# First attention loads issued before the stage hand-over, into tiles laid over dead ones, in a two-layer kernel on eight cores

## The edit

The tiles of stage at are laid in another order, so that the four key, four value, two query and two residual buffers and the mask lie over other tiles of cc. The sync queue no longer starts stage at with `cc_over`: it waits for the last output projection and the last gated rows of cc (last readers and writers of what lies under the buffers), and for the stores of the rows that it reads; then it issues the mask, two tiles of queries and residual rows and four of keys and values, and only then goes through `cc_over`. TensorE starts stage at with `stage_over(T_, "cc")` in place of `cc_over`: the ends of TensorE, VectorE and ScalarE in cc, without the stores. VectorE and ScalarE keep `cc_over`.

```diff
     at_es = contextlib.ExitStack()
-    mask_t = sb(at_es, "mask", 384, F32)
-    qb_t = pair(at_es, "qb", 1024)
+    h_t = pair(at_es, "h", 4096)
+    y4_t = sb(at_es, "y4", 1024, F32)
     kr_t = [sb(at_es, f"kr{i}", 1024) for i in range(4)]
     vr_t = [sb(at_es, f"vr{i}", 1024) for i in range(4)]
+    qb_t = pair(at_es, "qb", 1024)
     x3c_t = pair(at_es, "x3c", 1024)
+    mask_t = sb(at_es, "mask", 384, F32)
...
-    y4_t = sb(at_es, "y4", 1024, F32)
...
-    h_t = pair(at_es, "h", 4096)
...
     def at_sync(Y):
         pe, ve = PE["at"], VE["at"]
+        Y.wait_ge(*PE["cc"]("OP", NT - 1, 1))
+        Y.wait_ge(*VE["cc"]("og", NT - 1))
+        Y.wait_ge(*VE["cc"]("oss", NT - 1))
+        Y.dma_start(out=mask_t, in_=d_mask).then_inc(*ld_mask.done())
+
+        def queries(a): ...    # one dma_start into qb_t[a % 2]
+        def resid(a): ...      # one dma_start into x3c_t[a % 2]
+        def keys(kc): ...      # dma_starts into kr_t[kc % 4], vr_t[kc % 4]
+
+        Y.wait_ge(*st_q1(1))
+        for c in (0, 1):
+            Y.wait_ge(*st_x3[c](c))
+            queries(c)
+            resid(c)
+        Y.wait_ge(*st_v1(3))
+        Y.wait_ge(*st_x3f[0](2))
+        Y.wait_ge(*st_x3f[1](3))
+        for kc in range(4):
+            keys(kc)
         cc_over(Y)
-        Y.dma_start(out=mask_t, in_=d_mask).then_inc(*ld_mask.done())
-        for i in range(NT + 4):
+        for i in range(3, NT + 4):
             kc = i
-            if kc < NT:
-                if kc >= 4:
-                    Y.wait_ge(*pe("AV", kc - 3, 1))
-                Y.dma_start(out=kr_t[kc % 4], ...)
-                Y.dma_start(out=vr_t[kc % 4], ...)
+            if 4 <= kc < NT:
+                Y.wait_ge(*pe("AV", kc - 3, 1))
+                keys(kc)
             a = i - 1
-            if 0 <= a < NT:
-                if a >= 2:
-                    Y.wait_ge(*pe("SC", a - 2))
-                Y.dma_start(out=qb_t[a % 2], ...)
-                if a >= 2:
-                    Y.wait_ge(*ve("r4", a - 2))
-                Y.dma_start(out=x3c_t[a % 2], ...)
+            if a < NT:
+                Y.wait_ge(*pe("SC", a - 2))
+                queries(a)
+                Y.wait_ge(*ve("r4", a - 2))
+                resid(a)
...
     def at_tensor(T_):
         pe, ve, ac = PE["at"], VE["at"], AC["at"]
-        cc_over(T_)
+        stage_over(T_, "cc")
```

More of the change, by code:

```diff
@@ L1910, in at_sync, with queries, resid, keys @@
         pe, ve = PE["at"], VE["at"]
+        Y.wait_ge(*PE["cc"]("OP", NT - 1, 1))
+        Y.wait_ge(*VE["cc"]("og", NT - 1))
+        Y.wait_ge(*VE["cc"]("oss", NT - 1))
+        Y.dma_start(out=mask_t, in_=d_mask).then_inc(*ld_mask.done())
+        def queries(a):
+            Y.dma_start(out=qb_t[a % 2], in_=s_q1[:, a, :, :]).then_inc(*ld_q[a % 2].done(a))
+        def resid(a):
+            Y.dma_start(out=x3c_t[a % 2], in_=s_x3[:, a, :]).then_inc(*ld_x3c[a % 2].done(a))
+        def keys(kc):
+            Y.dma_start(out=kr_t[kc % 4], in_=s_x3f[:, kc, :, :]).then_inc(*ld_k[kc % 4].done(kc))
+            Y.dma_start(out=vr_t[kc % 4], in_=s_v1[:, kc, :]).then_inc(*ld_v[kc % 4].done(kc))
+        Y.wait_ge(*st_q1(1))
[8 more added lines that the diff above has]
+            keys(kc)
         cc_over(Y)
-        Y.dma_start(out=mask_t, in_=d_mask).then_inc(*ld_mask.done())
-        for i in range(NT + 4):
+        for i in range(3, NT + 4):
             kc = i
-            if kc < NT:
-                if kc >= 4:
-                    Y.wait_ge(*pe("AV", kc - 3, 1))
-                Y.dma_start(out=kr_t[kc % 4], in_=s_x3f[:, kc, :, :]).then_inc(*ld_k[kc % 4].done(kc))
-                Y.dma_start(out=vr_t[kc % 4], in_=s_v1[:, kc, :]).then_inc(*ld_v[kc % 4].done(kc))
-            a = i - 1
-            if 0 <= a < NT:
-                if a >= 2:
-                    Y.wait_ge(*pe("SC", a - 2))
-                Y.dma_start(out=qb_t[a % 2], in_=s_q1[:, a, :, :]).then_inc(*ld_q[a % 2].done(a))
-                if a >= 2:
-                    Y.wait_ge(*ve("r4", a - 2))
-                Y.dma_start(out=x3c_t[a % 2], in_=s_x3[:, a, :]).then_inc(*ld_x3c[a % 2].done(a))
+            if 4 <= kc < NT:
+                Y.wait_ge(*pe("AV", kc - 3, 1))
+                keys(kc)
+            a = i - 1
+            if a < NT:
[3 more added lines that the diff above has]
+                resid(a)
             c = i - 4
```

## The program it belongs to

```python
x = _layernorm(x + _L0_attn_ref(x, ...))      # stages pa, ps, and part of cc
x = _layernorm(x + _L0_ffn_ref(x, weight))    # stage cc
x = _layernorm(x + _L1_attn_ref(x, ...))      # stage at
x = _layernorm(x + _L1_ffn_ref(x, ...))       # stage at

def _L1_attn_ref(...):   # q, k, v = x@Wq+bq, ...
    scores = jnp.einsum('bnqd,bnkd->bnqk', qb, kb) * scale   # |i-j| <= 128 kept
    weights = jax.nn.softmax(scores, axis=-1)
    out = jnp.einsum('bnqk,bnkd->bnqd', weights, vb)
```

## Where the time went without the edit

| | us |
|---|---|
| median of 3 runs | 2604.04 |
| lowest, highest | 2597.28, 2612.37 |
| the profiled execution, its own time | 2619.79 |
| span of its slowest core (5) | 2618.3 |
| spans of its eight cores | 2591.5 to 2618.3 |
| TensorE idle before the first scores of stage at, cores 0, 2, 3, 5, 6, 7 | 23.26, 22.64, 25.52, 22.92, 22.30, 24.36 |

### Profiler output for the unedited kernel

The page is one execution under the profiler, slowest core; times in us unless marked ns, Lnnn a source line. Parts: engine busy times, 40 slices in busy tenths (PEclk is TensorE's granted clock), DMA queues, the critical chain, the costliest instruction groups (busy, mean ns, idle before and its releaser), DMA issues.

```text
span 2618.3 us, 58069 instructions; the slowest of 8 cores (2591.5 to 2618.3 us)
## 1 busy us (share of the span) xinstructions
PE 2195.9 (84%) x22280; PEld 1293.4 (49%) x22280; DVE 1435.9 (55%) x1893; ACT 1442.8 (55%) x1917; POOL 314.8 (12%) x199
## 2 busy tenths in 40 slices
PE   2699958788888888874789999993799999999997
PEld 2344425555555555663466666662344444444443
DVE  2488965455655655544555555542455555555552
ACT  5566757666666776755457777771333343333331
POOL 0000003112311311311111221211000000000000
PEclk9988977777777877765899999996899999999999
DMA  7931125564554345366556666676111212212011
GB/s 181 196 110 65 71 80 107 136 169 111 137 157 131 111 131 158 103 167 218 184 185 226 215 215 209 206 225 245 33 57 50 72 41 57 65 41 73 25 41 41
DMA packets 223402, 330.26 MB, mean 126 GB/s; under 512 B 146976, under 2 KB 160672, under 8 KB 215200
## 3 DMA queue, kind: packets, MB, share of 16 engines
q1 hardware_dynamic: 202736, 212.18, 27.1%
q0 software_dynamic: 13488, 64.04, 10.2%
q10 hardware_dynamic: 6912, 50.33, 5.8%
HBM read 260.17 MB, written 84.21 MB: 132 GB/s over the span
## 4 chain that ended last, share of the span: by engine, by line
PE 56%; DVE 18%; issue 11%; ACT 7%; DMA 5%; POOL 1%; SPq 0%; DVEq 0%; ACTq 0%; POOLq 0%
PE banks L2015 9%; PE banks L2002 8%; PE banks L347 7%; PE banks L1396 5%; PE banks L756 4%; PE banks L733 4%; DVE cv_sb L478 3%; PE banks L1446 2%; PE banks L1474 2%; DMA xt_sb<-xtok 2%; PE banks L849 2%; PE banks L847 2%; PE banks L742 1%; PE banks L745 1%; POOL es_sb L682 1%
## 5 line engine op out<-in xcount | busy, mean ns | idle before, releaser
L2002 PE MATMUL banks<-gw_sb,xqT_sb 128*128 128x512 fp8e4 x1024 | 243.5, 381 | 19.5 <-ACT g_sb L2081 18.4
L478 DVE SCALAR_TENSOR_TENSOR cv_sb<-pre_sb,convs_sb,cv_sb 128x2048 f32<-128x2048 f32 x96 | 225.7, 2351 | 33.4 <-ACT cv_sb L380 25.2
L2002 PE MATMUL banks<-wgu_sb,xqT_sb 128*128 128x512 fp8e4 x1024 | 241.9, 379 | 0.0
L2015 PE MATMUL banks<-wqv_sb,hT_sb 128*128 128x512 fp8e4 x1024 | 227.8, 381 | 7.3 <-DMA hT_sb<-h_sb 7.3
L2170 DVE SCALAR_TENSOR_TENSOR h_sb<-banks,xs_sb,g_sb 128x512 bf16<-128x512 f32 x128 | 94.6, 749 | 191.6 <-ACT g_sb L2081 87.7
L2081 ACT ACTIVATE g_sb<-banks,xs_sb 128x512 bf16<-128x512 f32 x128 | 84.7, 686 | 181.6 <-PE banks L2002 139.8
L682 POOL TENSOR_TENSOR es_sb<-e_sb,c_strict_sb 128x2048 f32<-128x2048 f32 x16 | 72.4, 4523 | 843.6 <-ACT e_sb L943 843.6
L2002 PEld LDWEIGHTS banks<-gw_sb,xqT_sb 128*128 128x128 bf16 x1024 | 98.0, 98 | 139.8 <-issue 30.5
L2015 PEld LDWEIGHTS banks<-wqv_sb,hT_sb 128*128 128x128 bf16 x1024 | 100.0, 98 | 126.5 <-issue 10.2
L2002 PEld LDWEIGHTS banks<-wgu_sb,xqT_sb 128*128 128x128 bf16 x1024 | 100.2, 98 | 120.9 <-issue 0.2
L756 PE MATMUL banks<-gw_sb,xnb_sb 128*128 128x512 bf16 x512 | 145.8, 436 | 12.2 <-DVE vb_sb L1083 10.3
(11 more groups left out here) (286 smaller groups left out, 4420.4 us busy)
## 6 DMA issues: line engine op xcount, KB each, us to landing
wf_sb<-wg ACTq DMA_DIRECT2D x16, 1024.0 KB, 7.6
wf_sb<-wu ACTq DMA_DIRECT2D x16, 1024.0 KB, 6.3
wf_sb<-wd ACTq DMA_DIRECT2D x16, 1024.0 KB, 6.1
wr_sb<-wg SPq DMA_DIRECT2D x32, 512.0 KB, 5.2
wr_sb<-wu SPq DMA_DIRECT2D x32, 512.0 KB, 4.9
wr_sb<-wd SPq DMA_DIRECT2D x32, 512.0 KB, 5.1
xt_sb<-xtok SPq DMA_DIRECT2D x16, 512.0 KB, 6.0
s_v<-post_sb SPq DMA_DIRECT2D x16, 512.0 KB, 3.3
```

The lines of the kernel that those rows point to most:

```text
L478: V.scalar_tensor_tensor(cv, pre[:, i:i + T], convs_t[:, jj * 4 + i:jj * 4 + i + 1], cv, OP.mult, OP.add).then_inc(*ve.done("cv", jj))
L2002: mm = T_.matmul(pb[bank], xqT_t[c % 2][:, k * 128:(k + 1) * 128], t[:, o:o + 512], start=(k == 0), stop=(k == NCH - 1))
L2015: mm = T_.matmul(pb[4 + half], hT_t[:, k * 128:(k + 1) * 128], td_t[:, o:o + 512], start=(k == 0), stop=(k == 31))
```

## On the chip

Faster: a run takes 0.57% less time than it did.

The kernel after takes 2589.78 us (median of 6 runs), against 2602.76 us for the kernel before in the same six rounds. Two of the six runs after and one of the six before fell in a slower state of the chip: the medians hold such runs, the ratios and the spans averaged over cores leave them out. The ratio is 0.9943, 95% interval 0.9917 to 0.9968: faster by 0.6%, or 14.8 us, with an interval from 8 to 22 us.

What follows compares the result with a forecast made beforehand. The prediction took the hand-over to stage at to be bound by a chain of transfers, not an engine. 18 us saved by early loads less 4 us of store delay gave 14 us, so 2590 us, between 2580 and 2600.

Steps and rivals of the forecast that it cites:

- the hand-over from one stage to the next hangs on three transfers: Hand-over to stage at: tile 14's store 13.89 us, last store 2.28 us, query load 13.01 us; TensorE idle 22.92 us.
- the early loads save 18 us: Start of stage at: VectorE reads the first scores at 1805.5 in place of 1823.5, 18 us sooner.
- VectorE's wait for the last store sets the new end: Start of stage at: TensorE forms scores from about 1803 while the last store lands; VectorE reads them at 1805.5.
- the loads find only part of their transfer time free: Before the hand-over: early loads need 10.8 us of transfers, 5.9 us is free from 1778 to 1790, 5 us falls on the chain.
- hold up the store of tile 14's values by about 4 us: Hand-over, store of tile 14's values: lands some 4 us later if the queues share, taken off the 18 us.
- How the loads hold it up: Before the hand-over: 5 us of loads fall where rounded weights and tile 14's store move; queues sharing delays the store 4 us.
- nothing later hides the gain: Rest of stage at: everything moves with its first scores, so the 18 us is not hidden later.
- The strongest way to the other side: Tile 14's store: 3.3 MB of loads go ahead at 169 GB/s, delaying it 19.5 us; time 2606 us; no separate chance given.

## Review

### Why the prediction was right

The prediction was 2590 us, 14 us less than 2604. The span averaged over the cores fell by 14.5 us, the ratio gives 14.8 with an interval from 8 to 22. That the median of the runs after is 2589.78 us is closer than these runs can tell, and luck; and whether the gain is over 0.5% (13 us) or just under lies within the interval.

The main cause: the first loads of the attention stage used to be issued only after the last store of the stage before had landed, and they cost a transfer in full view, 13.01 us for the query load alone on the slowest core, with TensorE, VectorE and ScalarE idle. Issued 30 us earlier (the query load, mean of eight cores, counted from TensorE's product for the values of tile 14), they land while the last tiles are still worked on. The step from the issue of the last store to the first softmax instruction fell from 21.73 to 3.46 us (mean of eight cores). With the loads alone put back behind that last store, the tiles' new places and TensorE's earlier start kept, that step was 21.72 us and the kernel took 2606.56 us, 1.0013 of before.

The points of the prediction one by one:

- That the hand-over from one stage to the next hangs on three transfers (the store of tile 14's values, the last store of values, the query load) and not on an engine: right. The two stores remained on the chain after the change.
- That the early loads save 18 us: right on the mean of the cores, 21.73 - 3.46 = 18.3 us. On core 5, from whose trace the 18 was read, it was 20.42 - 3.92 = 16.5 us: the prediction let VectorE read the scores 2.28 us behind the last store's issue, but that store now took 3.41 us and VectorE began 0.5 us after it. That the other cores had waited longer for their queries before makes up for it; so far the 18 is luck.
- That VectorE's wait for the last store sets the new end, and TensorE's score product runs beside that store: right. With TensorE made to wait for the store too, the softmax came 5.68 us behind its issue instead of 3.46.
- That the loads find only part of their transfer time free and hold up the store of tile 14's values by about 4 us: near in size, and the least certain term. The prediction found 5 us of transfers without room and put the delay at 4 without working that out. The step from that store's issue to the next value eviction grew from 14.15 to 17.77 us, by 3.6 (on core 5 from 13.98 to 19.55, by 5.6). But with the loads put back it was 15.92 in another execution, which makes it 1.9. With half of the bytes issued early it was 16.20. The growth is between 2 and 4 us; these runs do not settle it closer.
- How the loads hold it up: the store stands behind 4 MB of rounded weights on the GpSimd queue, and the loads on the sync queue draw on the same transfer time (DMA share 0.94 in the stretch where it was 0.54). That the store waits for the weights is shown: with the weights issued behind it, it landed in 5.6 us instead of 17.7 (means of the cores), and the step took 11.5 us, ended by TensorE. That the loads delay the weights is likely and not settled: the four weight loads landed 11.9 to 13.9 us behind their issue before (the median of the four on each core) and 15.0 to 17.9 after, but 11.1 to 17.3 with the loads put back. The Trainium skill, "DMA: Bandwidth & Descriptors", section "Issuing engines are not separate DMA queues", says that transfers started by the sync and by the GpSimd queue run on the same 16 engines and interleave. These traces agree as far as they go: the weights on the GpSimd queue landed some 16 us behind their issue with the loads in flight on the sync queue, 12.6 before and 14.2 with the loads put back (means of the cores).
- That nothing later hides the gain: right. From the first gate product to the end it is 777.1 us before and 777.5 after.
- The strongest way to the other side, all 3.3 MB moving at 169 GB/s ahead of that store, would have needed a delay of 19.5 us. The largest step after on any core is 19.55 us in all, some 5 us above the mean of before: the transfers did not stay at that rate, but went to 292 and 328 GB/s once there was more to move. The low rate was a lack of requests and not a limit: in the trace of before nothing at all moved from 1780 to 1784 us, and 317 GB/s from 1786 to 1790.

A further step that brought nothing is as useful: moving the 4 MB of weights behind the tile-14 store took 6.2 us off that store's step and added 7.7 us to the last store's. Past the loads, the hand-over still waits for the weights' bytes, and this change of order only chose which store waits; since it also issued the weights 6.2 us later, it does not show that no order would do better.

### What to carry to other kernels

At a stage boundary where every engine waits for "all of the stage before", ask for each first load of the next stage what it really needs: the bytes it reads, stored long ago, and the bytes it overwrites, which a different placement can make long dead; then it leaves the chain. Price the gain by the step from the last store's issue to the first use, and subtract what the moved bytes take from transfers that are already on the chain. To see a 0.6% gain in one profile, count from a mark next to the change on all cores (here from the value product of the last tile but one to the first gate product: 61.88 us before, 47.24 after): the spans of two executions can differ by more than the change through parts that it doesn't touch. Where each run lists the spans of its cores, their mean is steadier than the slowest core: ten runs of before lay within 6 us of each other by the mean, within 10 us by the slowest core.

### What the runs showed of the hardware

On core 5 a store of 256 KB that landed in 2.28 us with no weights issued just ahead of it took 13.89 us behind 4 MB of weight loads on the same queue, and 19.46 us when 3.3 MB more had just been issued on another queue. Issued ahead of the 4 MB, with those 3.3 MB still moving, it landed in 5.6 us (mean of the cores). How much of the growth from 13.89 to 19.46 is due to the other queue is open: the way from that store's issue to the next value eviction, which waits for it, was 17.77 us with those loads, and without them 14.15 in one execution and 15.92 in another (means of the cores).

TensorE started the first tile of the new stage at the 1.2 GHz level (granted clock 0.50 from 1784 us on) after 9.49 us of idle time, as it did after 22.92 us (0.50 from 1810 to 1840 before). Its score product took 1.86 us both times, and the first tile's path from softmax to gate product was the same to 0.1 us (17.87 and 17.89 us, means of the cores). The shorter pause bought no faster clock there.
